# First layer's edge stage of a graph kernel: what GpSimd computed is made by VectorE, tile by tile

## The chip, the cores and the metric

The kernel runs on one core of a Trainium2 chip. A core has five engines with queues of their own: TensorE (PE, with its weight loads shown as PEld), VectorE (DVE), ScalarE (ACT), GpSimd (POOL) and SyncE (SP). Each works through its instructions in order, and they wait for one another on semaphores. The metric is the device time of one execution in microseconds.

## The reference

Four stages run one after the other over 3125 nodes and 50,000 edges: a graph layer, a log-number linear layer, an attention layer over the edges, and a mixture of experts. The change lies in the first. For each edge, with `r` the unit vector of the edge:

```
s0, s1 = lin(x0[src], x1[src], ls0, ls1)            # 64 scalars, 64 vectors of 3
h0, h1 = fctp(s0, s1, sqrt(3)*r, ...)               # uses dot = sum_m x1[:, m]*r[m]
h0, h1 = lin(h0, h1, lh0, lh1)
sc   = leaky_relu(h0) @ lsc / 8                     # 64 scores
act  = softmax([sc, 192 zeros])                     # over 256 columns
o0, o1 = fctp(h0, h1, sqrt(3)*r, ...)
agg    = segment_sum(act * [o0, o1], dst)           # scatter by destination node
```

## The kernel before, in words

Edges are sorted by destination and padded to 400 tiles of 128 edges; four tiles (GT = 4) make a group, so there are 100 groups. A table of 3200 rows of 512 numbers (`tab0`) holds per node what can be computed before the edges: columns 0 to 64 the scalars, 64 to 256 the three vector components, 256 to 448 a product of the vectors, 448 to 512 a product for the scalar output. `edges0` gathers a row per edge and works on it. Groups run through a pipeline written out by hand in each engine's own instruction order, in a loop whose body holds four groups (UN = 4), with the first and last four groups written out:

- **GpSimd** issues four indirect DMAs per group (L627, each one tile of 128 rows into buffer `G`, four groups deep) and then, for the group before, adds the three products of `xm` up to the dot term (L684 and L686, written over columns 64 to 128 of `G`) and multiplies columns 448 to 512 by the edge's squared length (L689). Ahead of each group's gathers stands a one-column add (L625), which waits until ScalarE has copied that group's four source indices (`stage_sources`, L637). The gathers of group g also wait until group g-4 has been used: `uv_ok` (ScalarE's last read), `o0_ok` and `xt_ps`.
- **VectorE**, for group g: `turn(g+2)` (L708, one multiply over 768 columns, after the gathers of g+2 have landed), `vector_part(g-1)` (L766), `weights(g)` (L726, L729, L733, then the one-hots L605, then L736), `scalar_sum(g)` (L747), `turned(g)` (L759, for tiles UA to 4, UA = 2), and then four adds into the node sums (L775) with `scalar_part(g)` (L752) ahead of the third and `largest(g+1)` (L715, L719) ahead of the fourth. In every second group it first loads eight node positions into registers (`walk_values`).
- **TensorE**: `scored(g+1)` transposes columns 0 to 128 of `G` (L831, after `xr_ok`, the dot term), then the products of group g (L852), the hidden layer of g+1 (L837), the four sums of g-2 (L823) and the scores of g+1 (L844).
- **ScalarE**: `inputs(g+1)` (L889), `exps(g)` (L902 per tile, L905 for the zeros' exponential), `hidden(g+1)` (L894), `weighted(g)` (L911, four multiplies by the softmax's reciprocal), `vectors(g)` (L919 per tile and L924, three per tile for the first UA tiles).

Of the kernel before, what the change touches and what calls it, by code (L numbers as in the profile page):

```python
# [27 lines left out]
UA = 2  # L28
QUN = 10
RING = QUN * GT  # L30
T0W = 512
HEADS = 8
# [247 lines left out]
def setup(nc, d, k):  # L280

    with ExitStack() as ctx:
# [40 lines left out]
        with nc.Block() as block:  # L323
# [5 lines left out]
            @block.scalar  # L329
            def _(e):  # L330
                for i, n in enumerate(names):
                    e.dma_start(w[:, i, :], d[n]).then_inc(w_in, 16)
                e.dma_start(k["LSC2"][0:64, :], d["lsc"]).then_inc(w_in, 16)
                e.dma_start(k["LSC2"][64:128, :], d["lsc"]).then_inc(w_in, 16)
                e.wait_ge(w_in, 14 * 16)
                e.wait_ge(chain, 2)
                e.activation(norm[:, :], norm2[:, :], ACT.Sqrt).then_inc(sqrt_ok, 1)
# [19 lines left out]
            def _(e):  # L357
# [74 lines left out]
                e.tensor_scalar_mul(k["LSC2"][0:64, :], k["LSC2"][0:64, :], C)  # L432
                e.tensor_scalar_mul(k["LSC2"][64:128, :], k["LSC2"][64:128, :], -C).then_inc(ev3, 1)
# [175 lines left out]
def gathers(e, scr, carried, staged, landed, table, buffer, stage, used, un=UN, after=lambda g, b: None):  # L609

    e.memset(scr[:, :], 0.0).then_inc(carried, 1)

    def body(it):
        for b in range(un):
            g = it * un + b
            for sem, count in used(g):  # L620
                wait(e, sem, count)
            e.wait_ge(staged, g + 1)

            e.wait_ge(carried, g + 1)
            e.tensor_tensor(scr[:, 0:1], scr[:, 1:2], scr[:, 1:2], ALU.add).then_inc(carried, 1)  # L625
            for j in range(GT):
                e.indirect_dma_start(out=buffer(b, j), out_offset=None, in_=table,  # L627
                                     in_offset=bass.IndirectOffsetOnAxis(ap=stage[:, b, j:j + 1], axis=0)
                                     ).then_inc(landed[b], 16)
            after(g, b)  # L630
    rolled(e, NG // un, body)


def stage_sources(e, k, stage, g, b, it, landed, staged):

    wait(e, landed[b], it * 16 * GT)
    e.activation(stage[:, b, :], cols(k["src_i"], g * GT, GT), ACT.Copy).then_inc(staged, 1)  # L637


def edges0(nc, d, k):  # L640

    with ExitStack() as ctx:
        m = Mem(nc, ctx, "edges0")
        G = m.sb("G", [P, UN, GT, T0W])
        stage = m.sb("stage", [P, UN, GT], I32)
        scr = m.sb("scr", [P, 2])
        ring = m.sb("ring", [P, RING, A])
        xm = m.sb("xm", [P, 2, GT, 3, 64])
# [3 lines left out]
        mx = m.sb("mx", [P, GT])  # L652
        nm = m.sb("nm", [P, GT])
        ex = m.sb("ex", [P, GT, 64])
        en, zs, z, rz, enr = (m.sb(n, [P, GT]) for n in ("en", "zs", "z", "rz", "enr"))
# [12 lines left out]
        staged, xm_ok, xs_ok, xr_ok, xt_ps, xt_sb, h_ps, h_sb, p_ps, sc_ps = (S(n) for n in (  # L668
            "staged", "xm_ok", "xs_ok", "xr_ok", "xt_ps", "xt_sb", "h_ps", "h_sb", "p_ps", "sc_ps"))
        mx_ok, nm_ok, ex_ok, en_ok, z_ok, rz_ok, enr_ok, rr_ok, o0_ok, uv_ok, ud_ok, m0_ok, m1_ok = (S(n) for n in (  # L670
            "mx_ok", "nm_ok", "ex_ok", "en_ok", "z_ok", "rz_ok", "enr_ok", "rr_ok", "o0_ok", "uv_ok", "ud_ok", "m0_ok", "m1_ok"))
        hot_ok, sum_ps, acc_ok, scr_ok, q_ok, w_ok = (S(n) for n in (
            "hot_ok", "sum_ps", "acc_ok", "scr_ok", "q_ok", "w_ok"))
# [3 lines left out]
        with nc.Block() as block:  # L677
            @block.gpsimd
            def _(e):
                def direct(g, b):  # L680

                    e.wait_ge(xm_ok, g + 1)
                    wait(e, xr_ok, g)
                    e.tensor_tensor(xs[:, :, :], xm[:, b % 2, :, 0, :], xm[:, b % 2, :, 1, :], ALU.add).then_inc(xs_ok, 1)  # L684
                    e.wait_ge(xs_ok, g + 1)
                    e.tensor_tensor(G[:, b, :, 64:128], xs[:, :, :], xm[:, b % 2, :, 2, :], ALU.add).then_inc(xr_ok, 1)  # L686

                    q = G[:, b, :, 448:512]
                    e.tensor_tensor(q, q, cols(k["s2"], g * GT, GT).unsqueeze(2).to_broadcast([P, GT, 64]), ALU.mult).then_inc(q_ok, 1)  # L689


                gathers(e, scr, scr_ok, staged, landed, d["tab0"], lambda b, j: G[:, b, j, :], stage,
                        lambda g: [(uv_ok, g - UN + 1), (o0_ok, g - UN + 1), (xt_ps, g - UN + 1)],
                        after=lambda g, b: None if isinstance(g, int) and g == 0 else direct(g - 1, (b - 1) % UN))
                direct(NG - 1, (NG - 1) % UN)

            @block.vector
            def _(e):
# [3 lines left out]
                def turn(g, b, it):  # L702

                    e.wait_ge(landed[b], (it + 1) * 16 * GT)
                    x1 = G[:, b, :, 64:256].rearrange("p t (m u) -> p t m u", m=3)
                    r = tiles(k["r"], g * GT, GT).unsqueeze(3).to_broadcast([P, GT, 3, 64])
                    wait(e, xr_ok, g - 1)
                    e.tensor_tensor(xm[:, b % 2, :, :, :], x1, r, ALU.mult).then_inc(xm_ok, 1)  # L708

                def largest(g):  # L710

                    e.wait_ge(sc_ps, g + 1)
                    wait(e, nm_ok, g)
# [25 lines left out]
                def slot_of(g):  # L739
                    return (g % (RING // GT)) * GT  # L740
# [1342 lines left out]
```

## Time and profile before

| | |
|---|---|
| median of three runs | 2478.17 us (2475.22 to 2483.64) |
| the profiled execution | 2472.39 us |
| its span | 2470.7 us |
| busy in the span: PE, PEld | 1739.5 us (70%), 1218.0 us (49%) |
| DVE, ACT, POOL | 1681.1 us (68%), 1082.2 us (44%), 1247.1 us (50%) |
| edge stage, from its first gather to the last groups | about 148 us to 975 us |
| 300 to 900 us: PE, DVE, ACT, POOL busy, of 600 us | 449.82, 488.04, 452.09, 484.64 us |
| granted TensorE clock there | 0.85 of full speed |

The shares over the whole span are averages of stages with different limits. What counts for this change is the stretch from 148 to 975 us alone. The time from one instruction's start to the next one's start on the same engine, where neither waits, is called its pitch below; the durations in the rows are longer than the pitch, since the end of one instruction overlaps the beginning of the next. Gather instructions on GpSimd have gaps of 0.30 us between them that no wait explains ("issue"); they belong to their price.

### The profile page before, as it was taken

The page shows a single profiled execution, that of the slowest core. Times are in us where ns is not written, and L with a number is a line of the kernel's source. Part 1 is how long each engine was busy: PE and PEld are TensorE (multiplying, and loading weights), DVE is VectorE, ACT ScalarE, POOL GpSimd, SP SyncE. Part 2 cuts the span into 40 slices and gives each one's busy share as a digit, 9 for nine tenths or more (in the row PEclk, how much of TensorE's full clock was granted, in tenths as well). Part 3 has the DMA queues.
Part 4 walks back from the last instruction along what each step waited for, and adds up shares of the span by engine and source line. Part 5 has one row for each costly group of instructions (what it writes and reads, how often), then busy time and mean ns, then how long its engine had stood idle before and what let it go on. Part 6 is the DMA issues. An engine that isn't in the chain of part 4 may idle for free. (4 is left out here: it accounts for less than half of the span.)

```text
span 2470.7 us, 35126 instructions
## 1 busy us (share of the span) xinstructions
PE 1739.5 (70%) x7346; PEld 1218.0 (49%) x7347; DVE 1681.1 (68%) x3830; ACT 1082.2 (44%) x3895; POOL 1247.1 (50%) x1369
## 2 busy tenths in 40 slices
PE   2667777777777777457777777777777735059996
PEld 1546656666665565334444444444444414036664
DVE  4638787888888788753578888888888867124332
ACT  0237777777777776220333333333333301023332
POOL 0048787887888884000465555555555320533333
PEclk9558898888888888778889998999999965579998
DMA  2144444444444442015465554445555415233332
GB/s 77 63 129 128 127 136 122 133 136 125 131 135 132 123 124 63 7 63 196 152 172 144 144 145 137 137 136 140 144 144 144 112 53 187 77 114 56 56 55 31
DMA packets 116224, 286.08 MB, mean 116 GB/s; under 512 B 19735, under 2 KB 50870, under 8 KB 115990
## 3 DMA queue, kind: packets, MB, share of 16 engines
q0 software_dynamic: 78368, 236.61, 35.5%
q1 hardware_dynamic: 36630, 48.03, 5.9%
q8 instruction: 42, 0.69, 0.1%
q14 instruction: 64, 0.52, 0.1%
q10 hardware_dynamic: 1120, 0.23, 0.0%
HBM read 244.67 MB, written 41.19 MB: 116 GB/s over the span
## 5 line engine op out<-in xcount | busy, mean ns | idle before, releaser
L1313 POOL DMA_INDIRECT att_G<-vq,k_src_s x424 | 428.2, 1010 | 424.0 <-PE att_ps_a L1474 211.0
L627 POOL DMA_INDIRECT edges_G<-tab,edges_stage x400 | 416.7, 1042 | 118.8 <-issue 109.5
L1474 PE MATMUL att_ps_a<-att_G,k_X 128*128 128x264 f32 x848 | 315.8, 503 | 133.8 <-DVE att_G L1388 73.3
L1474 PEld LDWEIGHTS att_ps_a<-att_G,k_X 128*128 128x128 f32 x848 | 158.8, 226 | 282.2 <-DVE l_acc L1398 160.3
L1398 DVE TENSOR_TENSOR l_acc<-l_acc,att_ps_a 128x264 f32 x424 | 181.2, 427 | 100.7 <-PE att_ps_a L1474 75.1
L1506 ACT ACTIVATE att_hotT<-att_ps_t 128x512 f32<-128x512 f32 x106 | 62.6, 591 | 404.7 <-PE att_ps_t L1431 404.7
L823 PEld LDWEIGHTS edges_ps_a<-edges_ring,edges_hot 128*128 128x128 f32 x848 | 180.6, 216 | 103.3 <-issue 82.1
L823 PE MATMUL edges_ps_a<-edges_ring,edges_hot 128*128 x848 | 227.5, 414 | 4.4 <-DVE l_acc L775 4.4
L831 PE MATMUL edges_ps_x<-k_ident,edges_G 128*128 128x128 f32 x400 | 81.9, 339 | 193.8 <-POOL edges_G L686 193.5
L1439 PE MATMUL att_ps_k<-l_K,att_hotT 128*128 x848 | 211.8, 393 | 4.1 <-DVE att_G L1330 3.7
L775 DVE TENSOR_TENSOR l_acc<-l_acc,edges_ps_a 128x256 f32 x424 | 175.6, 414 | 35.1 <-DVE l_acc L775 17.7
L1845 POOL DMA_INDIRECT out_x<-experts_yw,experts_xg x57 | 88.5, 1552 | 197.0 <-ACT experts_yw L1945 175.6
L1439 PEld LDWEIGHTS att_ps_k<-l_K,att_hotT 128*128 128x128 f32 x848 | 154.8, 192 | 36.3 <-issue 18.9
L708 DVE TENSOR_TENSOR edges_xm<-edges_G,l_r 128x768 f32<-128x768 f32 x100 | 95.9, 959 | 110.1 <-DMA edges_G<-tab,edges_stage 110.1
L852 PE MATMUL edges_ps_p<-l_WO,edges_XT 128*128 128x128 f32 x800 | 144.7, 340 | 19.7 <-ACT edges_o L924 19.3
L831 PEld LDWEIGHTS edges_ps_x<-k_ident,edges_G 128*128 128x128 f32 x400 | 53.7, 171 | 205.4 <-POOL edges_G L686 137.2
L919 ACT ACTIVATE edges_ye<-edges_G,edges_enr 128x192 f32<-128x192 f32 x400 | 148.0, 442 | 0.0
L852 PEld LDWEIGHTS edges_ps_p<-l_WO,edges_XT 128*128 128x128 f32 x800 | 131.3, 248 | 28.1 <-issue 27.7
L837 PE MATMUL edges_ps_h<-edges_XT,l_WH 128*128 128x512 f32 x200 | 141.1, 796 | 0.7 <-ACT edges_XT L889 0.7
L1330 DVE TENSOR_TENSOR att_G<-att_G,att_ps_k 128x1024 f32<-128x1024 f32 x106 | 127.3, 1201 | 16.0 <-DMA att_G<-vq,k_src_s 12.4
L1498 ACT ACTIVATE k_X<-k_iota,l_nstep 128x128 f32<-128x128 f32 x424 | 134.0, 388 | 8.8 <-PEq L120 8.8
L1335 DVE TENSOR_REDUCE att_S<-att_G 128x32 f32<-128x1024 f32 x106 | 129.1, 1218 | 2.8
(347 smaller groups left out, 3716.5 us busy)
## 6 DMA issues: line engine op xcount, KB each, us to landing
k_W<-in_W SPq DMA_DIRECT2D x2, 4096.0 KB, 28.2
xg<-k_zeros POOLq DMA_DIRECT2D x1, 7353.0 KB, 36.6
experts_xg<-xg SPq DMA_DIRECT2D x57, 129.0 KB, 2.1
att_G<-vq,k_src_s POOLq DMA_INDIRECT x424, 3.7
tab<-nodes_row SPq DMA_DIRECT2D x25, 256.0 KB, 2.0
edges_G<-tab,edges_stage POOLq DMA_INDIRECT x400, 3.6
vq<-qkv_row SPq DMA_DIRECT2D x25, 256.0 KB, 2.0
k_X<-in_x SPq DMA_DIRECT2D x1, 3200.0 KB, 12.5
```

Of the source, the lines that this page charges most:

```text
L627: e.indirect_dma_start(out=buffer(b, j), out_offset=None, in_=table, in_offset=bass.IndirectOffsetOnAxis(ap=stage[:, b, j:j + 1], axis=0)) ...
L775: e.tensor_tensor(place(acc, n, D), place(acc, n, D), ps_a[j][:, 0:D], ALU.add).then_inc(acc_ok, 1)
L823: e.matmul(ps_a[j][:, 0:D], hot[:, b % 2, j, :], place(ring, slot, D), start=True, stop=True).then_inc(sum_ps, 1)
L831: x = e.transpose(ps_x[:, t * P:(t + 1) * P], G[:, b, t, 0:128], k["ident"][:, :])
L837: e.matmul(ps_h[:, :], k["WH"][:, :], XT[:, b % 2, :], start=True, stop=True).then_inc(h_ps, 1)
L852: x = e.matmul(ps_p[:, t * P:(t + 1) * P], XT[:, b % 2, t * P:(t + 1) * P], k["WO"][:, :], start=True, stop=True)
L919: e.activation(ye[:, t, :], G[:, b, t, 256:448], ACT.Identity, scale=enr[:, t:t + 1])
L1313: e.indirect_dma_start(out=G[:, (g % NB) * GT + j, :], out_offset=None, in_=d["vq"], in_offset=bass.IndirectOffsetOnAxis(ap=k["src_s"][:, ...
L1398: e.tensor_tensor(a, a, ps_a[s % 2][:, 0:A], ALU.add).then_inc(acc_ok, 1)
L1439: x = e.matmul(ps_k[g % 2][:, j * D:(j + 1) * D], hotT[:, g % 2, j * P:(j + 1) * P], place(k["K"], to[j], D), start=True, stop=True)
L1474: e.matmul(ps_a[s % 2][:, 0:A], hot[:, g % 12, j, :], G[:, (g % NB) * GT + j, 0:A], start=True, stop=True).then_inc(sum_ps, 1)
L1498: x = e.activation(hot[:, g % 12, j, :], k["iota"][:, 0:P], ACT.Abs, bias=k["nstep"][:, s:s + 1])
```

## The change

Six things change in `edges0`. GpSimd keeps only the gathers: they are written out for all 100 groups and read their indices straight from `src_i`; the copies on ScalarE (L637) and the one-column adds (L625) go. The dot term is made by VectorE in `turn`: a multiply of 256 columns, a wait for it, four `scalar_tensor_tensor` of 64 columns (one per tile, with that tile's component of `r` as a per-partition scalar read from memory), a wait, and four more. The squared length is multiplied in `scalar_sum`, in four such instructions in place of one add over 256 columns. The softmax's reciprocal is multiplied in `scalar_part`, in four such instructions in place of one multiply, and ScalarE's `weighted` goes. The scores are made negative and get a 65th column of zero, so that one minimum gives the bias (L719 goes) and the 65th exponential is that of the zeros (L905 goes; 192 becomes 191, as that column is already in the sum). UA goes from 2 to 3, so ScalarE makes three tiles of `o1` and VectorE one.

```diff
-UA = 2
+UA = 3
+SC0 = 65
...
-                e.tensor_scalar_mul(k["LSC2"][0:64, :], k["LSC2"][0:64, :], C)
-                e.tensor_scalar_mul(k["LSC2"][64:128, :], k["LSC2"][64:128, :], -C).then_inc(ev3, 1)
+                e.memset(k["LSC2"][:, 64:SC0], 0.0)
+                e.tensor_scalar_mul(k["LSC2"][0:64, 0:64], k["LSC2"][0:64, 0:64], -C)
+                e.tensor_scalar_mul(k["LSC2"][64:128, 0:64], k["LSC2"][64:128, 0:64], C).then_inc(ev3, 1)
...
             @block.gpsimd
             def _(e):
-                def direct(g, b):
-                    e.wait_ge(xm_ok, g + 1)
-                    wait(e, xr_ok, g)
-                    e.tensor_tensor(xs[:, :, :], xm[:, b % 2, :, 0, :], xm[:, b % 2, :, 1, :], ALU.add).then_inc(xs_ok, 1)
-                    e.wait_ge(xs_ok, g + 1)
-                    e.tensor_tensor(G[:, b, :, 64:128], xs[:, :, :], xm[:, b % 2, :, 2, :], ALU.add).then_inc(xr_ok, 1)
-                    q = G[:, b, :, 448:512]
-                    e.tensor_tensor(q, q, cols(k["s2"], g * GT, GT).unsqueeze(2).to_broadcast([P, GT, 64]), ALU.mult).then_inc(q_ok, 1)
...
+                for g in range(NG):
+                    b = g % UN
+                    wait(e, uv_ok, g - UN + 1)
+                    wait(e, o0_ok, g - UN + 1)
+                    wait(e, xt_ps, g - UN + 1)
+                    for j in range(GT):
+                        e.indirect_dma_start(out=G[:, b, j, :], out_offset=None, in_=d["tab0"],
+                                             in_offset=bass.IndirectOffsetOnAxis(ap=cols(k["src_i"], g * GT + j, 1), axis=0)
+                                             ).then_inc(landed[b], 16)
...
                 def turn(g, b, it):
                     e.wait_ge(landed[b], (it + 1) * 16 * GT)
-                    x1 = G[:, b, :, 64:256].rearrange("p t (m u) -> p t m u", m=3)
-                    r = tiles(k["r"], g * GT, GT).unsqueeze(3).to_broadcast([P, GT, 3, 64])
-                    wait(e, xr_ok, g - 1)
-                    e.tensor_tensor(xm[:, b % 2, :, :, :], x1, r, ALU.mult).then_inc(xm_ok, 1)
+                    wait(e, xr_ok, g)
+                    e.tensor_tensor(xs[:, :, :], G[:, b, :, 64:128],
+                                    tiles(k["r"], g * GT, GT)[:, :, 0:1].to_broadcast([P, GT, 64]), ALU.mult).then_inc(xm_ok, 1)
+                    e.wait_ge(xm_ok, g + 1)
+                    for t in range(GT):
+                        x = e.scalar_tensor_tensor(xm[:, t, :], G[:, b, t, 128:192], cols(k["rf"], g * GT * 3 + 3 * t + 1, 1), xs[:, t, :],
+                                                   ALU.mult, ALU.add)
+                    x.then_inc(xs_ok, 1)
+                    e.wait_ge(xs_ok, g + 1)
+                    for t in range(GT):
+                        x = e.scalar_tensor_tensor(G[:, b, t, 64:128], G[:, b, t, 192:256], cols(k["rf"], g * GT * 3 + 3 * t + 2, 1), xm[:, t, :],
+                                                   ALU.mult, ALU.add)
+                    x.then_inc(xr_ok, 1)
...
                     sc = ps_s[:, 0:GT * SC0].rearrange("p (t c) -> p t c", t=GT)
-                    e.tensor_reduce(mx[:, :], sc, AX.X, ALU.max).then_inc(mx_ok, 1)
...
-                    e.tensor_scalar(nm[:, :], mx[:, :], -1.0, 0.0, ALU.mult, ALU.min).then_inc(nm_ok, 1)
+                    e.tensor_reduce(nm[:, :], sc, AX.X, ALU.min).then_inc(nm_ok, 1)
...
-                    e.tensor_tensor(o0[:, :, :], four(ps_p)[:, :, 0:64], G[:, b, :, 448:512], ALU.add).then_inc(o0_ok, 1)
+                    for t in range(GT):
+                        x = e.scalar_tensor_tensor(o0[:, t, :], G[:, b, t, 448:512], cols(k["s2"], g * GT + t, 1), four(ps_p)[:, t, 0:64],
+                                                   ALU.mult, ALU.add)
+                    x.then_inc(o0_ok, 1)
...
-                    e.tensor_tensor(tiles(ring, slot_of(g), GT)[:, :, 0:64], o0[:, :, :], ex[:, :, :], ALU.mult).then_inc(m0_ok, 1)
+                    for t in range(GT):
+                        x = e.scalar_tensor_tensor(tiles(ring, slot_of(g), GT)[:, t, 0:64], o0[:, t, :], rz[:, t:t + 1], ex[:, t, 0:64],
+                                                   ALU.mult, ALU.mult)
+                    x.then_inc(m0_ok, 1)
```

## Rows read from the trace of the kernel before

**Rows 1.** GpSimd's timeline: start us, us, engine, line, operation, count, [idle before <-releaser]
```profile
158.68 0.73 POOL L684 TENSOR_TENSOR edges_xs<-edges_xm 128x256 f32<-128x256 f32 x1
...
617.72 0.95 POOL L627 DMA_INDIRECT edges_G<-tab,edges_stage  x1 [0.30 <-issue]
618.70 0.73 POOL L684 TENSOR_TENSOR edges_xs<-edges_xm 128x256 f32<-128x256 f32 x1
...
621.09 0.97 POOL L627 DMA_INDIRECT edges_G<-tab,edges_stage  x1
...
625.02 0.95 POOL L627 DMA_INDIRECT edges_G<-tab,edges_stage  x1 [0.30 <-issue]
...
956.27 1.37 POOL L684 TENSOR_TENSOR edges_xs<-edges_xm 128x256 f32<-128x256 f32 x1 [2.10 <-DVE edges_xm L708]
```

**Rows 2.** Groups by line, 300 to 900 us: form, count | busy, mean ns | idle before
```profile
L627 POOL DMA_INDIRECT edges_G<-tab,edges_stage x298 | 310.0, 1040 | 89.8 <-issue 82.7 <-DVE edges_xm L708 0.3
...
L625 POOL TENSOR_TENSOR edges_scr<-edges_scr 128x1 f32<-128x1 f32 x75 | 20.1, 268 | 18.6 <-ACT edges_stage L637 18.4
```

**Rows 3.** VectorE's timeline, one whole group without a wait for others
```profile
613.06 0.99 DVE L708 TENSOR_TENSOR edges_xm<-edges_G,l_r 128x768 f32<-128x768 f32 x1
613.97 0.94 DVE L766 TENSOR_TENSOR edges_ring<-edges_ye,edges_o 128x768 f32 x1
614.84 0.15 DVE L726 SCALAR_TENSOR_TENSOR edges_z<-edges_en,edges_zs 128x4 f32<-128x4 f32 x1
...
616.04 0.42 DVE L747 TENSOR_TENSOR edges_o<-edges_ps_p,edges_G 128x256 f32<-128x256 f32 x1
616.37 0.55 DVE L759 TENSOR_TENSOR edges_o<-edges_ps_p,edges_rr 128x384 f32<-128x384 f32 x1
616.84 0.41 DVE L775 TENSOR_TENSOR l_acc<-l_acc,edges_ps_a 128x256 f32 x1
617.45 0.42 DVE L775 TENSOR_TENSOR l_acc<-l_acc,edges_ps_a 128x256 f32 x1 [0.20 <-DVE l_acc L775]
617.79 0.42 DVE L752 TENSOR_TENSOR edges_ring<-edges_o,edges_ex 128x256 f32 x1
618.12 0.41 DVE L775 TENSOR_TENSOR l_acc<-l_acc,edges_ps_a 128x256 f32 x1
618.46 0.42 DVE L715 TENSOR_REDUCE edges_mx<-edges_ps_s 128x4 f32<-128x256 f32 x1
618.91 0.56 DVE L719 TENSOR_SCALAR edges_nm<-edges_mx 128x4 f32<-128x4 f32 x1
619.38 0.41 DVE L775 TENSOR_TENSOR l_acc<-l_acc,edges_ps_a 128x256 f32 x1
621.66 0.96 DVE L708 TENSOR_TENSOR edges_xm<-edges_G,l_r 128x768 f32<-128x768 f32 x1 [1.87 <-DMA edges_G<-tab,edges_stage]
```

**Rows 4.** VectorE's timeline in the stage before: short instructions, two with two per-partition scalars
```profile
101.38 0.31 DVE L530 TENSOR_SCALAR nodes_row<-k_X,k_mv,k_rstd 128x64 f32<-128x64 f32 x1 [1.23 <-DMA tab<-nodes_row]
101.61 0.45 DVE L531 TENSOR_SCALAR nodes_row<-k_X,k_mv,k_rstd 128x192 f32<-128x192 f32 x1
102.09 0.23 DVE L535 TENSOR_TENSOR k_X<-k_X,nodes_row 128x64 f32<-128x64 f32 x1
102.23 0.37 DVE L536 TENSOR_TENSOR k_X<-k_X,nodes_row 128x192 f32<-128x192 f32 x1
```

**Rows 5.** Groups by line on VectorE, 28 to 52 us: one scalar from memory, and constants
```profile
L385 DVE TENSOR_SCALAR_CACHE_REDUCE setup_hit<-setup_ends,setup_step_tile 128x400 f32<-128x400 f32 x4 | 2.5, 630 | 0.1
...
L383 DVE SCALAR_TENSOR_TENSOR setup_ends<-setup_ps_r,k_iota 128x400 f32<-128x400 f32 x1 | 0.6, 574 | 0.0
```

**Rows 6.** VectorE's timeline, group 98, where no gather is left to wait for
```profile
963.43 0.96 DVE L766 TENSOR_TENSOR edges_ring<-edges_ye,edges_o 128x768 f32<-128x768 f32 x1 [0.32 <-issue]
```

**Rows 7.** Groups by line on VectorE, 160 to 960 us
```profile
L752 DVE TENSOR_TENSOR edges_ring<-edges_o,edges_ex 128x256 f32 (+1 forms) x97 | 58.9, 608 | 1.7 <-ACT edges_ex L911 1.6
```

**Rows 8.** ScalarE's timeline: the six short instructions of one group
```profile
601.39 1.30 ACT L924 ACTIVATE edges_o<-edges_ps_p,edges_rr 128x64 f32<-128x64 f32 x6
```

## What the change should do to the time

> **What bounds the kernel now.** I read the busy shares by stretch first. In the middle of the edge stage four engines are each busy about three quarters of the time or more, so the shares name no bound, and the timelines have to. GpSimd's timeline shows its limit. From the first add of the dot term, group 0 at 158.68, to the last, group 99 at 956.27, are 99 periods, so a group takes 797.59 / 99 = 8.06 us [rows 1]. One group on GpSimd is the tensor part from 618.70 to 621.09, 2.39 us, and four gathers from 621.09 to 625.97, 4.88 us: 7.27 us with no wait at all [rows 1]. What lies between 7.27 and 8.06 is also on GpSimd: the one-column add waits for ScalarE's copy, 18.4 us in 75 groups, 0.25 each, and the gathers are longer on the mean, 1.040 us against 0.95, which is 4 x 0.09 = 0.36 [rows 1, 2]. 7.27 + 0.25 + 0.36 = 7.88, within 0.2 of the period. GpSimd is the bound, and it is held in part by VectorE.
>
> VectorE comes second, and close. The reader should follow one whole group on it: from 613.06 each instruction follows the one before, until the add at 619.38, which would let the next one start 0.34 later (as from 617.45 to 617.79), at 619.72; the next product then waits 1.87 us for gathered rows [rows 3]. So VectorE's own work is 619.72 - 613.06 = **6.66 us** of the 8.06.
>
> **Part 1, GpSimd.** The adds of the dot term, the squared length, and the one-column add go; four gathers of 1.040 with 0.30 between them stay, at most 4 x 1.34 = 5.4 us per group [rows 1, 2]. That the gathers are written out and read `src_i` directly I cost at nothing: the instruction is the same, and GpSimd is covered by the engines above 5.4 us. If their gap doubled to 0.60 they would take 6.6 us, still covered. GpSimd stops being the bound; a gain of up to 8.06 - 5.4 is open. What is late next is VectorE or the buffer loop.
>
> **Part 2, VectorE.** Everything hangs on the price of a `scalar_tensor_tensor` of 64 columns with its scalar in memory, which the kernel before doesn't have. The nearest rows: a 64-column `tensor_tensor` lets the next start after 102.23 - 102.09 = 0.14 us; a 64-column operation with two scalars from memory after 101.61 - 101.38 = 0.23 [rows 4]. One scalar alone: at 400 columns the operation with one from memory takes 630 ns, the one with a constant 574, so 0.056 more [rows 5]. I take 0.14 + 0.06 = **0.20 us**; the bounds are 0.14 (the scalar's read is hidden) and 0.23. There are 16 of them: 8 in `turn`, 4 in `scalar_sum`, 4 in `scalar_part`.
>
> A rule speaks to this. The row says 0.14 for 64 columns [rows 4]. The Trainium skill, Vector Engine (DVE) Microarchitecture Reference, section Measured stream behaviour on trn2, puts a built-in one- or two-source operation at about 75 ns plus 1.04 ns a column, which is 0.14 here and agrees with the row; taken for all sixteen, whatever their scalar, it makes 2.27 us of what I count as 3.20, which is the case of rival A.
>
> The sum per group, each pitch from the whole group where no other is named:
> - Gone: L708 0.91 (613.06 to 613.97), L747 0.33 (616.04 to 616.37), L752 0.33 (617.79 to 618.12), L715 and L719 0.92 (618.46 to 619.38) [rows 3]. L759 falls from 0.47 to 0.27, as 384 columns become 192 (a 192-column product is 0.18 shorter than 384: 0.37 against 0.55) [rows 3, 4]. That leaves 6.66 - 0.91 - 0.33 - 0.33 - 0.92 - 0.20 = 3.97.
> - The one minimum: 0.34, like another 256-column operation that isn't waited for (618.12 to 618.46) [rows 3]. Now 4.31.
> - `turn`: a 256-column product that is waited for, 0.42 + 0.03 = 0.45. The 0.03 is the gap behind L531, which ends at 102.06 and is followed at 102.09 by an instruction that waits for it [rows 4]. The second wait costs the tail of an instruction, 0.08, and 0.03: 0.11. An add that waits for the add before it shows a gap of 0.20 instead [rows 3]; if that holds here, both waits cost 0.34 more together. I take 0.03, since the addresses of L535 come from the loop's counter like those here, while the add's come from loaded registers. Now 4.87.
> - Sixteen at 0.20: 3.20. Now **8.07 us**.
> - The loading of eight node positions, every second group. Before, it lay under the wait for gathered rows [rows 3]. In group 98, which has no such wait, the next product comes 0.32 us late with "issue" as its reason, and 0.08 of its overlap is gone as well: 0.40 [rows 6]. Per group 0.20, with bounds 0 (it is hidden) and 0.40. Now **8.27 us**.
>
> GpSimd's adds also held VectorE up: L752 is 608 ns on the mean where the undisturbed one is 420 [rows 3, 7]. That is gone, but my count starts from an undisturbed group, so nothing more is to be taken off. The Trainium skill, SBUF — State Buffer, section Who interferes with whom, says that GpSimd shares one port pair with VectorE as an exclusive lock; the row agrees, and it is the best argument for the change, but its gain lies in time that VectorE had to spare.
>
> **Part 3, the waits on GpSimd's buffers.** `G` is four groups deep and `turn` runs two ahead, so two periods must hold: the last read of group g, the four gathers of g+4, their landing, `turn(g+4)`, and the way to the last read of group g+2. Gathers 0.3 + 4.88, landing 3.0 (the gather of 617.72 ends at 618.67, the product starts at 621.66), `turn` 2.16, L766 0.87, from L726 to L747 1.20, `scalar_sum` 0.80, `turned` 0.35, nine short ScalarE instructions 9 x 0.22 = 1.95 [rows 1, 3, 8]. Sum 15.5 us, 7.76 per group. It is below 8.27 and doesn't decide, but by only half a microsecond.
>
> **Part 4, ScalarE.** It loses four multiplies, the copy and one exponential, and gains three short instructions, 0.65 us [rows 8]. `exps(g+1)` needs the minimum, which is ready some 4.8 us after `weights(g)` starts (1.20 + 0.80 + 0.27 + adds 0.61 + 0.34 + `scalar_part` 0.80 + add 0.34 + the minimum's 0.42 and a little) [rows 3]; the four exponentials and the reading of their sums are eight short instructions, at 0.22 some 1.8 us [rows 8], and VectorE asks for them at 8.27. No wait there, so I cost it at nothing; with the 1.7 us of cover gone it would show as a wait of L726. TensorE has the same work and gets the dot term earlier; I cost it at nothing too, and if its cover goes, VectorE's minimum waits for the scores.
>
> **The sum.** The period goes from 8.06 to 8.27: +0.21 x 98 = +20.6 us. The head gets about 1.5 us shorter, as the first dot term needn't queue behind gathers, and the last two groups, without `turn`, about 0.5 each: -2.5. +18 us on the profiled execution's 2472.4 is 2490.5. That execution is 5.8 us below the median of the runs, so on the level of the median it is 2478.2 + 18 = **2496 us**.
>
> **Rival A: the scalar's read is hidden.** The price is 0.14. VectorE's sum is 7.11 + 0.20 = 7.3, the buffer loop 15.5 - 12 x 0.06 = 14.8, or 7.40 per group, and the loop decides. (8.06 - 7.40) x 98 = 65 us less, and 2.5 less at head and tail: 2411. For it: short operations run at 0.14 [rows 4]. Against it: two kinds of rows show the extra time, and the one with two scalars shows it in the pitch [rows 4, 5]. Faster than before holds whenever the price is under 0.18.
>
> **Rival B: the waits inside `turn` cost what the add's does.** 0.34 more per group gives 8.61, +54 - 2.5 = 2530 us. With a price of 0.23 on top it is 9.1, near 2577. For it: the gap of 0.20 stands behind every such add [rows 3]. Against it: L535 [rows 4].
>
> **Rival C: the node positions stay hidden and nothing else waits.** 8.07, which is the period of before by another engine: -2 us, 2477. The chain has changed its bound and not its time.
>
> **Rival D: the dot term is early, but TensorE or the landing holds the loop.** If gathers are held by VectorE's operations as the longer mean shows, the buffer loop grows by up to 4 x 0.09 = 0.36 and reaches 7.9 [rows 1, 2]; only together with half a microsecond more of landing does it pass VectorE's sum. That gives 8.3 to 8.5, on the side of the forecast.
>
> **How the numbers follow.** Forecast, VectorE at 8.15 to 8.45: 0.45. A with everything that makes the price smaller: 0.20. B and its like: 0.12. C: 0.15. D: 0.08. Faster by over 0.3% (7.4 us, about what a measurement of this kernel can tell) is A: 0.20. Within 0.3%, C and the low end of the forecast: 0.20. Slower 0.60. The range reaches from a price of 0.17 with some of the rest hidden (7.76 by either sum, -32 us, 2446) to a little above B, 2540; about 0.1 lies below and 0.07 above.
>
> **What would show it.** GpSimd idle with "ScalarE's o" or the products as the reason ahead of each group's first gather; VectorE busy almost without a gap, 16 instructions with a pitch near 0.20 and a duration near 0.28; the wait of VectorE for gathered rows, 1.87 us in the row, nearly gone; a gap of about 0.3 us ahead of `turn` in every second group. Durations near 0.22 would make A right. Gaps of 0.2 behind L708's successor would make B right. If VectorE still waits for gathered rows in most groups, the buffer loop decides, and my sum for it is too small.

## The result, and the profile after

| | before | after |
|---|---|---|
| median | 2476.69 us (4 runs, 2471.85 to 2483.64) | 2520.1 us (4 runs, 2518.09 to 2527.32) |
| the profiled execution | 2472.39 us | 2527.32 us |
| ratio, with its 95% interval | | 1.0175 [1.0146, 1.0204] |
| 300 to 900 us: PE, DVE, ACT, POOL busy, of 600 us | 449.82, 488.04, 452.09, 484.64 | 418.13, 531.88, 394.73, 273.46 |

The change costs 43 us by the medians, 1.75%. The sign, the engine and the range (2445 to 2540) were right; the forecast of +18 us was less than half of it.

The busy line of the page of the changed kernel, and its group of gathers (columns as in section 5 of the page: busy, mean ns, idle before, releaser):

```profile
PE 1733.5 (69%) x7346; PEld 1207.9 (48%) x7347; DVE 1792.1 (71%) x5131; ACT 1043.8 (41%) x3595; POOL 988.0 (39%) x968
...
L655 POOL DMA_INDIRECT edges_G<-tab,k_src_i x400 | 397.2, 993 | 586.1 <-ACT edges_o L885 361.4
```

GpSimd was the bound [rows 1]; now it sits 361 us waiting for ScalarE's last read of a buffer, and a gather takes 0.993 us on the mean where it took 1.040 [rows 2]. Work did leave the engine that was the bound. VectorE took it, and more slowly. Its timeline, one group from `vector_part` to the next (start us, us, line, operation, count, idle before):

```profile
599.81 0.95 DVE L736 TENSOR_TENSOR edges_ring<-edges_ye,edges_o 128x768 f32 x1
...
601.91 0.85 DVE L713 SCALAR_TENSOR_TENSOR edges_o<-edges_G,l_s,edges_ps_p 128x64 f32<-128x64 f32 x4
602.67 0.35 DVE L729 TENSOR_TENSOR edges_o<-edges_ps_p,edges_rr 128x192 f32<-128x192 f32 x1
602.94 0.41 DVE L745 TENSOR_TENSOR l_acc<-l_acc,edges_ps_a 128x256 f32 x1
603.56 0.42 DVE L745 TENSOR_TENSOR l_acc<-l_acc,edges_ps_a 128x256 f32 x1 [0.21 <-DVE l_acc L745]
603.90 0.87 DVE L720 SCALAR_TENSOR_TENSOR edges_ring<-edges_o,edges_rz,edges_ex 128x64 f32 x4
604.68 0.42 DVE L745 TENSOR_TENSOR l_acc<-l_acc,edges_ps_a 128x256 f32 x1
605.01 0.42 DVE L686 TENSOR_REDUCE edges_nm<-edges_ps_s 128x4 f32<-128x260 f32 x1
605.35 0.41 DVE L745 TENSOR_TENSOR l_acc<-l_acc,edges_ps_a 128x256 f32 x1
605.68 0.42 DVE L668 TENSOR_TENSOR edges_xs<-edges_G,l_r 128x256 f32<-128x256 f32 x1
606.26 0.87 DVE L672 SCALAR_TENSOR_TENSOR edges_xm<-edges_G,l_r,edges_xs 128x64 f32<-128x64 f32 x4 [0.16 <-DVE edges_xs L668]
607.28 0.87 DVE L677 SCALAR_TENSOR_TENSOR edges_G<-edges_G,l_r,edges_xm 128x64 f32<-128x64 f32 x4
608.07 0.95 DVE L736 TENSOR_TENSOR edges_ring<-edges_ye,edges_o 128x768 f32 x1
```

This answers to [rows 3]. No instruction of it waits for another engine: VectorE's own work is the period, 608.07 - 599.81 = 8.26 us in a group without a load of node positions. Four of the new instructions take 0.76 to 0.78 (601.91 to 602.67, 603.90 to 604.68), a pitch of 0.195. The three starts of `turn` are 0.58 and 1.02 apart, where the prediction has 0.45 and 4 x 0.20 + 0.11 = 0.91. The other thing to see is the start of `turn` over one pass of the loop, four groups (same view, its rows on L668):

```profile
719.14 0.42 DVE L668 TENSOR_TENSOR edges_xs<-edges_G,l_r 128x256 f32<-128x256 f32 x1 [1.03 <-issue]
...
727.40 0.42 DVE L668 TENSOR_TENSOR edges_xs<-edges_G,l_r 128x256 f32<-128x256 f32 x1
...
736.28 0.42 DVE L668 TENSOR_TENSOR edges_xs<-edges_G,l_r 128x256 f32<-128x256 f32 x1 [0.58 <-issue]
...
744.53 0.42 DVE L668 TENSOR_TENSOR edges_xs<-edges_G,l_r 128x256 f32<-128x256 f32 x1
...
753.86 0.43 DVE L668 TENSOR_TENSOR edges_xs<-edges_G,l_r 128x256 f32<-128x256 f32 x1 [1.03 <-issue]
```

The groups take 8.26, 8.88, 8.25 and 9.33 us, 8.68 on the mean. Each load of positions stops VectorE, once by 0.58 and once, where the loop's branch comes too, by 1.03. That is 8.68 - 8.26 = 0.42 per group on the mean.

The sequencer's own instructions (the view of one line over a short window; DVEq is VectorE's sequencer) show what stands in these gaps. In order: L672 inside the group above, and the load of positions ahead of 719.14:

```profile
L672 DVEq FUSED_REGOPS  x4: 57/57/64, 606.1 to 606.5; - x4
...
L598 DVEq TENSOR_LOAD <-k_walk_n x1: 598/598/598, 718.2 to 718.2; - x1
```

Ahead of each 64-column instruction the sequencer works out an address from the loop's counter, 57 ns, and the load itself takes 598 ns. The Trainium skill, DMA: Bandwidth & Descriptors, section Latency and other measured facts, gives a floor of about 600 ns for such a load. The trace agrees for this one, of eight positions, at 598; but 141 such loads later in the same trace (1012 to 2063 us), nearly all of four positions, have a median of 346 ns, so 600 is no floor here, and the measurement decides. In groups that are written out and not looped, the same three instructions of `turn` come without the gap:

```profile
996.23 0.42 DVE L668 TENSOR_TENSOR edges_xs<-edges_G,l_r 128x256 f32<-128x256 f32 x1 [0.45 <-DMA edges_G<-tab,k_src_i]
996.68 0.87 DVE L672 SCALAR_TENSOR_TENSOR edges_xm<-edges_G,l_r,edges_xs 128x64 f32<-128x64 f32 x4
997.59 0.92 DVE L677 SCALAR_TENSOR_TENSOR edges_G<-edges_G,l_r,edges_xm 128x64 f32<-128x64 f32 x4
```

Here the distances are 0.45 and 0.91, what was forecast for the loop.

All periods below are (last start - first start) / 99 of VectorE's first product of a group. For the changed kernel: (1004.23 - 156.39) / 99 = 8.56, against 8.06 before [rows 1], +0.50 x 99 = +50 of the 55 us between the two profiled executions. The other 5 us lie behind the edge stage, where nothing was changed.

### The profile page after: what moved, and what is told of

It reads as the page before. It is cut to its first block and busy times, and to the rows that moved or that the text cites. A ratio compares the mean times of both kernels' runs of the same rounds, so it can differ in the third digit from the quotient of the medians.

```text
span 2525.6 us, 36338 instructions
## 1 busy us (share of the span) xinstructions
PE 1733.5 (69%) x7346; PEld 1207.9 (48%) x7347; DVE 1792.1 (71%) x5131; ACT 1043.8 (41%) x3595; POOL 988.0 (39%) x968
## 5 line engine op out<-in xcount | busy, mean ns | idle before, releaser
L655 POOL DMA_INDIRECT edges_G<-tab,k_src_i x400 | 397.2, 993 | 586.1 <-ACT edges_o L885 361.4
L821 PE MATMUL edges_ps_p<-l_WO,edges_XT 128*128 128x128 f32 x800 | 153.6, 352 | 253.1 <-ACT edges_o L885 253.1
L793 PEld LDWEIGHTS edges_ps_a<-edges_ring,edges_hot 128*128 128x128 f32 x848 | 187.2, 223 | 107.5 <-issue 84.2
L793 PE MATMUL edges_ps_a<-edges_ring,edges_hot 128*128 x848 | 232.6, 422 | 4.9 <-DVE l_acc L745 4.9
L885 ACT ACTIVATE edges_o<-edges_ps_p,edges_rr 128x64 f32<-128x64 f32 x900 | 195.5, 334 | 31.1 <-DVE edges_o L729 31.0
L1344 DVE TENSOR_TENSOR att_G<-att_G 128x1024 f32<-128x1024 f32 x106 | 127.0, 1219 | 0.2 <-ACT att_G L1489 0.2
L1839 PE MATMUL experts_ps_y<-k_W,experts_HT 128*128 x456 | 111.9, 388 | 18.0 <-ACT experts_HT L1896 18.0
```

Source lines behind the costliest of these rows:

```text
L655: e.indirect_dma_start(out=G[:, b, j, :], out_offset=None, in_=d["tab0"], in_offset=bass.IndirectOffsetOnAxis(ap=cols(k["src_i"], g * GT + ...
L793: e.matmul(ps_a[j][:, 0:D], hot[:, b % 2, j, :], place(ring, slot, D), start=True, stop=True).then_inc(sum_ps, 1)
L821: x = e.matmul(ps_p[:, t * P:(t + 1) * P], XT[:, b % 2, t * P:(t + 1) * P], k["WO"][:, :], start=True, stop=True)
L885: x = e.activation(o1[:, t, c, :], four(ps_p)[:, t, 64:128], ACT.Identity, scale=rr[:, t, c:c + 1])
L1839: x = e.matmul(ps_y[j][:, 0:D], HT[:, j, c * P:(c + 1) * P], cols(W2, at + c * D, D), start=c == 0, stop=c == HC - 1)
```

## The experiments

Theory: VectorE alone is the period, and its excess has three parts: the scalar read from memory, the gaps behind the two waits in `turn`, and the loads of positions. Rivals: the buffer loop or GpSimd holds the period, and the time that VectorE loses matters little. Ratios are against the kernel before, measured beside each kernel; its own median was between 2473.6 and 2479.8 us there, so two times of different sections compare to some 6 us. Intervals are 95%.

### The sixteen scalars as constants

```diff
-cols(k["rf"], g * GT * 3 + 3 * t + 1, 1), xs[:, t, :],
+0.5, xs[:, t, :],
```
and so in the other three places. The dot term, squared length and division are then not the reference's.

> The sixteen 64-column operations per group take the constant 0.5 in place of their per-partition scalar (the dot term, the squared length and the softmax division are thus wrong); count, order and sizes stay. Theory, VectorE's instruction stream is the bound and each scalar from memory costs 0.055 us of pitch: 16 x 0.055 = 0.9 us per group go, and the two waits inside turn, whose next instruction no longer takes an address from the loop's counter, give back 0.13 each. The period falls from 8.56 to about 7.5 and may then rest on the gather buffers (7.4 by my loop sum less the shorter turn); about 2420 us. Rival, the reading of the scalar is hidden and only the instruction count costs: at most the 0.26 of the waits goes, 2495 us. Rival, the gather buffers are the bound in the changed kernel already: under 20 us less.

2430.18 us, 0.9815 [0.9751, 0.9879]; period 7.63. The timeline of `turn`:

```profile
602.88 0.42 DVE L668 TENSOR_TENSOR edges_xs<-edges_G,l_r 128x256 f32<-128x256 f32 x1
603.33 0.63 DVE L672 SCALAR_TENSOR_TENSOR edges_xm<-edges_G,edges_xs 128x64 f32<-128x64 f32 x4
604.00 0.63 DVE L677 SCALAR_TENSOR_TENSOR edges_G<-edges_G,edges_xm 128x64 f32<-128x64 f32 x4
604.55 0.95 DVE L736 TENSOR_TENSOR edges_ring<-edges_ye,edges_o 128x768 f32 x1
```

And what VectorE waited for, 200 to 900 us (sum, times, longest), here and then, in the last line, in the changed kernel:

```profile
DVE edges_xs L668 <- DMA edges_G<-tab,k_src_i: 26.7, 29, 1.1
DVE edges_xs L668 <- issue: 9.0, 16, 0.6
DVE l_acc L745 <- PE edges_ps_a L793: 8.5, 38, 0.3
DVE edges_nm L686 <- PE edges_ps_s L813: 7.5, 16, 0.6
```
```profile
DVE edges_xs L668 <- issue: 32.3, 40, 1.1
```

Four take 0.55, a pitch of 0.14, where four with the scalar in memory take 0.78: the read costs 0.055 to 0.06 of pitch each. With constants there is also no address to work out from the counter, and the gaps in `turn` are gone (0.45, and 0.67 = 0.55 + 0.12), so this run takes away two of the three parts. The first line must not be read as a wait for gathered rows. The first two lines together are 35.7 us in 45 places, 0.79 each; in the changed kernel the gaps of the position loads are 32.3 in 40, 0.81 each, of the same sizes, 0.58 and 1.03. They are the same gaps, and the profile names the rows where these land during the load. So the loop over the buffers sets no time here; VectorE's own work and its loads do, with (8.5 + 7.5) / 91 = 0.18 per group of waits for TensorE, which now come into view: 8.69 - 16 x 0.055 - 0.26 + 0.18 = 7.73, where 7.68 is measured from 200 to 900 us.

### The position loads behind `vector_part`

```diff
-                        if b % 2 == 0 and not (fixed and g < 2):
-                            to = walk_values(nc, e, k, "walk_n", g - 2, 2)
                         if not (last and b + 2 >= UN):
                             turn(g + 2, (b + 2) % UN, ...)
                         if not (fixed and g == 0):
                             vector_part(g - 1)
+                        if b % 2 == 0 and not (fixed and g < 2):
+                            to = walk_values(nc, e, k, "walk_n", g - 2, 2)
```

> The loading of the eight node positions moves from ahead of turn to behind vector_part, where more than a microsecond of VectorE work is queued ahead of it. Theory, the gaps of 0.58 and 1.03 us ahead of the product are the sequencer loading registers (and branching back) with nothing queued for the engine: 0.2 to 0.4 us per group go, 20 to 40 us less, 2480 to 2500. The gap of the loop's branch, up to 0.45 per four groups, may stay. Rival, the load makes the engine drain wherever it stands: no change, within 5 us of 2520.

2491.09 us, 1.0058 [1.0027, 1.0088]; period 8.25. The waits of VectorE there, and no gap of "issue" where the load now stands, as the 768-column product covers it:

```profile
DVE edges_xm L672 <- DVE edges_xs L668: 13.2, 84, 0.2
DVE edges_xs L668 <- issue: 6.0, 21, 0.4
```

In the changed kernel the second row reads 32.3 us in 40 places. What was expected came. The period falls by 0.31, the gaps by 32.3 / 80 - 6.0 / 84 = 0.33. What is left is the branch, once per pass. 29 us of the 43 were the place of this one step.

### VectorE's loop written out

```diff
-                body(0)
-                with e.Fori(1, NI - 1) as it:
-                    body(it)
+                for it in range(NI - 1):
+                    body(it)
```

> VectorE's loop is written out for all groups, so addresses and semaphore counts are constants and no branch is left; the rest is the changed kernel. Theory, the gaps of 0.16 behind the two waits in turn come from addresses computed from the loop's counter after the wait: they become 0.03, 0.26 us per group, and the branch's 0.11 per group goes as well: 30 to 37 us less, 2483 to 2490. Rival, the gaps belong to scalar_tensor_tensor after a wait, whatever its address: under 12 us less. A longer time would mean that fetching the written-out instructions costs more than it saves.

2474.03 us, 0.9979 [0.9947, 1.0011]; period 8.08. Its `turn`:

```profile
604.51 0.42 DVE L668 TENSOR_TENSOR edges_xs<-edges_G,l_r 128x256 f32<-128x256 f32 x1 [0.27 <-issue]
604.97 0.87 DVE L672 SCALAR_TENSOR_TENSOR edges_xm<-edges_G,l_r,edges_xs 128x64 f32<-128x64 f32 x4
605.88 0.87 DVE L677 SCALAR_TENSOR_TENSOR edges_G<-edges_G,l_r,edges_xm 128x64 f32<-128x64 f32 x4
606.67 0.95 DVE L736 TENSOR_TENSOR edges_ring<-edges_ye,edges_o 128x768 f32<-128x768 f32 x1
```

Distances 0.46, 0.91, 0.79, with the same duration of one instruction, and the sequencer has no register instruction on L672. So the gap is that of an address out of the loop's counter behind a wait: 0.26 per group for two waits. Four instructions still take 0.79 (605.88 to 606.67), so the 0.055 that a constant saves is the reading of the scalar and not the working out of its address. The run gained 46 us over the changed kernel, more than expected, because the gap at the loads shrank as well: 0.27 here, and 11.2 us in 40 places in all. It is the changed kernel's arithmetic with no change of order, and no measurable difference from before.

### `turn` as three wide instructions on VectorE

```diff
-                    e.tensor_tensor(xs[:, :, :], G[:, b, :, 64:128], ...
-                    (wait, four of 64 columns, wait, four of 64 columns)
+                    e.tensor_tensor(xm[:, :, :, :], x1, r, ALU.mult).then_inc(xm_ok, 1)
+                    e.wait_ge(xm_ok, g + 1)
+                    e.tensor_tensor(xs[:, :, :], xm[:, :, 0, :], xm[:, :, 1, :], ALU.add).then_inc(xs_ok, 1)
+                    e.wait_ge(xs_ok, g + 1)
+                    e.tensor_tensor(G[:, b, :, 64:128], xs[:, :, :], xm[:, :, 2, :], ALU.add).then_inc(xr_ok, 1)
```

> turn in the changed kernel is made of three wide instructions on VectorE instead of nine: the old product over 768 columns and two adds over 256; the rest of the change stays. Theory, VectorE's stream is the bound: 1.02 + 0.45 + 0.34 = 1.81 us in place of 2.39, 0.58 less per group, period about 8.0, 57 us less, about 2463. Rival, gather buffers or TensorE hold the loop by now: under 30 us less.

2469.36 us, 0.9969 [0.9941, 0.9998]; period 8.03. The rows of `turn`, in a looped group:

```profile
601.91 0.96 DVE L670 TENSOR_TENSOR edges_xm<-edges_G,l_r 128x768 f32<-128x768 f32 x1 [0.58 <-issue]
602.91 0.42 DVE L672 TENSOR_TENSOR edges_xs<-edges_xm 128x256 f32<-128x256 f32 x1
603.37 0.43 DVE L674 TENSOR_TENSOR edges_G<-edges_xs,edges_xm 128x256 f32<-128x256 f32 x1
```

Three instructions do in 1.80 us (601.91 to 603.37, and 0.34 for the last) what nine did in 2.39 (605.68 to 608.07), in the loop, and with gaps of 0.03 behind both waits: these adds have no address from the counter. The waits' counts are still worked out from it in this kernel, so the gap belongs to the address and not to the count or the loop. The 51 us gained are near the 57 expected, so VectorE's work was still the period.

### The gathers written out, and nothing else

The kernel before, without `stage_sources` and the one-column adds; the dot term, the squared length, the division and VectorE's part are as they were.

```diff
-                gathers(e, scr, scr_ok, staged ...
+                for g in range(NG):
+                    (waits on uv_ok, o0_ok, xt_ps)
+                    for j in range(GT):
+                        e.indirect_dma_start(... cols(k["src_i"], g * GT + j, 1) ...).then_inc(landed[b], 16)
+                    if g > 0:
+                        direct(g - 1, (b - 1) % UN)
...
-                            stage_sources(e, k, stage, g + UN, b, it + 1, landed, staged)
```

> Of the change only this part, on the kernel before: the gathers are written out and read src_i directly; ScalarE's index copies and GpSimd's one-column adds go. GpSimd keeps its three adds and products. Theory, GpSimd bounds the kernel before, and the copies held it: the period becomes its own 4.88 + 0.36 + 2.06 = 7.3 us, VectorE's 6.66 with what GpSimd takes from it fits beside it: 7.3 to 7.6, 45 to 75 us less than before, 2405 to 2435. Rival, in the kernel before the gather buffers' loop decides and the copies only stand in the shadow of it: within 15 us of before.

2422.49 us, 0.979 [0.9743, 0.9837]; the time is within what was expected, the period, 7.63, is 0.03 above. One part of the change alone makes the kernel 2.1% faster, the whole makes it 1.75% slower. GpSimd no longer queues behind ScalarE's copy (0.25 and an instruction of 0.27 per group [rows 2]). VectorE waits for gathered rows in nearly every group, in every second one with the load of positions under the same gap:

```profile
DVE edges_xm L716 <- DMA edges_G<-tab,k_src_i: 56.1, 89, 1.9
```

### The dot term's adds given back to GpSimd, in the changed kernel

```diff
+                    e.tensor_tensor(xs[:, :, :], xm[:, b % 2, :, 0, :], xm[:, b % 2, :, 1, :], ALU.add)   (on GpSimd)
+                    e.tensor_tensor(G[:, b, :, 64:128], xs[:, :, :], xm[:, b % 2, :, 2, :], ALU.add)      (on GpSimd)
```

> The changed kernel with the dot term made as before: one 768-column product on VectorE, two adds on GpSimd behind the gathers of the next group; squared length and division stay on VectorE. Theory, the change is slower for the nine instructions of turn alone: VectorE has 8.26 - 2.39 + 0.91 = 6.78, plus 0.44 for positions and branch, 7.2; GpSimd 5.24 + 1.55 = 6.8. Period 7.2 to 7.5, 105 to 135 us less than the changed kernel, 2385 to 2415. Rival, GpSimd and VectorE hold each other up in the shared stretches so that the gain is under half: over 2450.

2461.73 us, 0.996 [0.9937, 0.9983]; period 7.95: a miss, by some 50 us, and over 2450, where the rival was put. VectorE's groups there, 200 to 900 us:

```profile
L721 DVE SCALAR_TENSOR_TENSOR edges_ring<-edges_o,edges_rz,edges_ex 128x64 f32 x350 | 130.6, 432 | 0.0
...
L714 DVE SCALAR_TENSOR_TENSOR edges_o<-edges_G,l_s,edges_ps_p 128x64 f32<-128x64 f32 x352 | 74.6, 273 | 0.0
...
L703 DVE TENSOR_TENSOR edges_rr<-l_r,edges_enr 128x12 f32<-128x12 f32 x88 | 31.7, 360 | 0.0
```

One place in its timeline, GpSimd and VectorE side by side:

```profile
603.22 0.73 POOL L654 TENSOR_TENSOR edges_G<-edges_xs,edges_xm 128x256 f32<-128x256 f32 x1
603.42 1.20 DVE L721 SCALAR_TENSOR_TENSOR edges_ring<-edges_o,edges_rz,edges_ex 128x64 f32 x4
```

L721 is `scalar_part`. It reads two tiles of SBUF and takes 432 ns on the mean, where the changed kernel has 279; L714, with one input in PSUM, keeps its 273. In the rows, GpSimd's add of 0.73 covers the first part of the four, and they take 1.20 in place of 0.87. That is the pattern which the Trainium skill, SBUF — State Buffer, section Who interferes with whom, describes: a VectorE instruction with two SBUF inputs and a GpSimd instruction that reads SBUF shut each other out; outside VectorE's 2-port modes, an instruction of it with at most one SBUF input doesn't. L703, a short product of two SBUF tiles, shows it too: 360 ns on the mean, 164 in the changed kernel. Together 4 x 0.153 + 0.196 = 0.81 us per group, and that is the whole miss: 7.2 expected, (894.19 - 205.41) / 86 = 8.01 measured from 200 to 900 us. VectorE is still the bound; its only gaps at the product are those of the position loads, which were in the expected sum. The expectation had left out what the prediction had read from [rows 7]: the time that GpSimd's adds take from VectorE comes back as soon as GpSimd adds again.

### The division back on ScalarE as well, and the squared length on GpSimd

Both with the loads behind `vector_part`; the second also gives the squared length to GpSimd.

```diff
+                    for t in range(GT):
+                        x = e.activation(ex[:, t, 0:64], ex[:, t, 0:64], ACT.Identity, scale=rz[:, t:t + 1])   (on ScalarE)
...
+                    e.tensor_tensor(q, q, cols(k["s2"], g * GT, GT)..., ALU.mult).then_inc(q_ok, 1)           (on GpSimd, second only)
```

> As the run before, and the softmax division back on ScalarE (four multiplies of ex, then one product on VectorE), and the positions loaded behind vector_part. VectorE 6.78 - 0.44 + 0.15 = 6.5, ScalarE 6.5, GpSimd 6.8: none of them is the bound any more; the gather buffers' loop, 8.2 of gathers and landing and some 6.1 of work for two groups, 14.3 / 2 = 7.1, is. About 2370 to 2390. Rival, VectorE stays the bound: then the 0.75 per group that it loses show in full, and the time falls by 70 us against the run before.

> As the run before, and the product with the squared length on GpSimd again, as in the kernel before. VectorE 6.1, GpSimd 6.8 + 0.64 = 7.4: GpSimd is the bound again, period 7.4 to 7.6, about 2405 to 2430, 30 us slower than the run before. Rival, the gather buffers' loop decides in both: within 8 us of it.

2445.46 us, 0.9877 [0.9827, 0.9927], period 7.84, and 2445.32 us, 0.9887 [0.9838, 0.9935], period 7.81. The first is a miss by 55 us and the second by 15, and the two are alike, which was written down as what the buffer loop would give. It was the hint at UA = 3: nine short instructions on ScalarE where six stood, at the end of the loop over GpSimd's buffers. The waits of the first one's VectorE and GpSimd:

```profile
DVE edges_xm L680 <- DMA edges_G<-tab,k_src_i: 93.0, 77, 2.8
...
POOL edges_G L662 <- ACT edges_o L891: 88.5, 64, 2.8
```

### UA = 2 in three kernels

```diff
-UA = 3
+UA = 2
```

Into the second and the first of the pair above, and into the changed kernel itself.

> Dot term and squared length added by GpSimd, division on ScalarE, position loads behind the vector part, as in the run that took 2445.3 us, and UA = 2 again: ScalarE makes two tiles of o1 and VectorE two. If ScalarE's three more short instructions are what lengthened the loop over GpSimd's buffers, that loop gets 0.65 us shorter and VectorE's part in it 0.18 longer, over two periods: 0.24 less per group, 2415 to 2425 us. If instead the single minimum with its 65th column or the moved loads keep that kernel behind the one with the gathers alone (2422.5), nothing changes: 2440 to 2455.

> The dot term's adds on GpSimd, squared length by VectorE, division on ScalarE, loads behind the vector part, as in the run that took 2445.5 us, with UA = 2. By the same theory (ScalarE's tail decides, VectorE waits about 0.9 us per group for gathered rows) 2420 to 2430 us. If VectorE, 0.20 us per group longer, decides instead: 2460 to 2470.

> The changed kernel whole, with UA = 2 only. If VectorE's own work is the period there (8.56 us, no wait for others), its product over 384 columns in place of 192 costs 0.18 us per group: 2535 to 2545 us, slower than the changed kernel by 15 to 25. If the loop over the buffers with ScalarE's tail decides there too: 2495 to 2510, faster.

| | UA = 3 | UA = 2 | ratio of UA = 2 to before |
|---|---|---|---|
| dot term and squared length on GpSimd | 2445.32, period 7.81 | 2415.61, period 7.51 | 0.9748 [0.9712, 0.9785] |
| dot term on GpSimd | 2445.46, period 7.84 | 2417.1, period 7.51 | 0.9736 [0.9695, 0.9778] |
| the changed kernel | 2520.1, period 8.56 | 2541.35, period 8.76 | 1.0244 [1.0205, 1.0283] |

One constant, with both signs. The first and the third came as the theory expected, the second 3 us under it. In the first two, with UA = 3, the loop over the buffers is the bound, ScalarE's three instructions lie on it, and taking them off gains 28 to 30 us, though VectorE's work grows. In the second of them the two waits shown above become:

```profile
DVE edges_xm L680 <- DMA edges_G<-tab,k_src_i: 52.0, 52, 1.7
...
POOL edges_G L662 <- ACT edges_o L891: 51.6, 63, 2.2
```

In the changed kernel VectorE is the bound, its product over 384 columns costs 0.20 per group more, and the time grows by 21. It settles which engine's work the 8.56 was. These two are the fastest kernels of the study; their intervals overlap with each other and with that of the gathers alone (0.979), so no order among the three is shown.

### The fastest arrangement, with VectorE's loop written out

> As the first of these four (dot term and squared length on GpSimd, UA = 2), and VectorE's groups written out instead of looped. The gaps behind VectorE's waits and its loop's branch go. The waits for gathered rows are longer than those gaps, but part of the gaps lies on the buffer loop (between the landing and the freeing of the buffers): 2400 to 2420 us, 5 to 15 below the first of these. If none of them lies on the loop, the same time as the first within 5.

2435.82 us, 0.9837 [0.9792, 0.9882]; period 7.67: a miss, 20 us slower than the same kernel with the loop. GpSimd's gathers, first with the loop, then written out (200 to 900 us):

```profile
L664 POOL DMA_INDIRECT edges_G<-tab,k_src_i x371 | 376.8, 1016 | 113.1 <-issue 92.8 <-ACT edges_o L891 14.5
```
```profile
L664 POOL DMA_INDIRECT edges_G<-tab,k_src_i x365 | 386.4, 1059 | 108.7 <-issue 88.3 <-ACT edges_o L890 11.4
```

In both GpSimd waits for ScalarE only 11 to 15 us of 700: it is the bound again, at 4 x 1.016 + 0.783 + 0.783 + 0.611 = 6.2 us of instructions and some 1.3 of gaps. Taking gaps from VectorE could then gain nothing. That each gather takes 43 ns longer, 4 x 0.043 = 0.17 per group, is the whole difference of the periods (0.16); why it takes longer is open. The kernel with the changed arithmetic written out shows it too (1.061 against 0.991 us), without harm, as GpSimd had time to spare there. It isn't peculiar to a written-out loop: with VectorE's loop kept, the gathers take 1.084 us in the second kernel of the table with UA = 2, and 1.091 in the one with `turn` of three instructions.

## Why the prediction was wrong in size

By its own steps:

- **What bounds, GpSimd relieved, VectorE next**: right. No wait for others is left in VectorE's looped groups, and the changed kernel follows VectorE's work in both directions.
- **The price of 0.20 for one 64-column instruction with its scalar in memory**: right, 0.195; the sixteen sum to 3.12, 0.08 less than forecast. The 0.056 was the difference of two operations of different kinds [rows 5], so that it fits to 1 ns is in part luck. Rival A fell by this number. The run with constants, which has its 0.14 and the cheap waits of the forecast, took 2430 and not its 2411: not because of the buffers, but because the loads, here too, cost 0.42 in place of 0.20, and VectorE waited 0.18 for TensorE. The rule of the Trainium skill, Vector Engine (DVE) Microarchitecture Reference, section Measured stream behaviour on trn2, of 75 ns and 1.04 a column, holds for the instructions with constants (0.14), not for these; the measurement decides.
- **The two waits in `turn` at 0.03: wrong.** They cost 0.16 each, 0.26 per group more. The step argued that L535's address comes from the loop's counter as well. The trace of before has no register instruction of the sequencer on L535 (25 instructions, 86.0 to 129.5 us), so [rows 4] was a row of another kind. Rival B had the effect, at 0.34 in place of 0.26; its 2530 is 10 us off, the forecast 24.
- **The loads of node positions at 0.20: wrong.** 0.42 per group. The one row it stood on [rows 6] is in a written-out group, without the branch and with a gap of 0.32, where the looped ones have 0.58 and 1.03. The upper bound given, 0.40, was a little too low as well.
- **The base of the difference: off by 0.05.** 8.27 is a sum for a steady group, 8.06 a mean over all. From 200 to 900 us the steady period before was (899.07 - 201.95) / 86 = 8.11, and after it is (892.68 - 206.42) / 79 = 8.69. By its own sum the forecast should have been +0.16 per group, not +0.21. The mean is lower because of the opening, in which the first products come 5 and 7 us apart.

Put together: 8.27 + 0.26 + 0.22 - 0.08 = 8.67, where 8.69 is measured. The steady period grew by 0.58, the forecast had 0.21: its terms were 0.40 too small, and only 0.05 of that was hidden by the base. Over the 91 periods behind the sixth this is +52 us (737.57 to 789.30 us); the first six are 3.6 us shorter together (45.39 to 41.79), where the forecast had 1.5, and the last two 1.0 longer: +49 from the first product to the last. ScalarE and TensorE cost nothing, as forecast. That UA = 3 was worth having is true only as long as VectorE is the bound; with GpSimd's work back, it costs 28 us, by the loop that part 3 had put half a microsecond below.

## What to carry to other kernels

Splitting a wide instruction into short ones with a scalar each costs more than the columns say: here 0.055 us of pitch per scalar, a register instruction of the sequencer for each address out of a loop's counter, and 0.13 us more behind each wait that such an address follows. Read the price of a wait from a row of the same kind (looped or written out, with or without register instructions of the sequencer), and place a load of registers behind the longest instruction of its engine: that alone was worth 29 us. And take a change apart before judging it: the part that took a copy and a wait off GpSimd was worth 2.1%, and the rest, which moved arithmetic to VectorE, lost that and 1.75% more.

## What the runs showed that was not expected

- A wait for the engine's own last result shows 0.03 us where the next instruction's address is fixed, and 0.16 where it is worked out from the loop's counter. The older add's 0.20, whose addresses come from loaded registers, stays in the kernel whose loop is written out (16.9 us in 81 places, 0.21 each).
- The load of eight positions is 598 ns of the sequencer (346 for four), and shows as a gap of 0.58 or 1.03 behind a 256-column instruction, and as none behind a 768-column one.
- A gap takes the name of what came last in it. In the run with constants 29 gaps bear the name of the gathered rows, and have the sizes of the position loads' gaps. The size of a gap has to be held against the same place in another run before its name is believed.
- Writing out VectorE's loop went with longer gathers on GpSimd, 1.016 to 1.059 us and 0.991 to 1.061, but so did changes that kept the loop. No run here tells why.
